# Three unread full-height products per step in the scores of a two-layer vision tower

## The chip, the core and the metric

The kernel runs on one core of one Trainium2 chip. The metric is the device time of one launch in microseconds (us), lower is better. A core has a matrix engine (TensorE, PE in the rows; its weight loads are listed apart as PEld), a vector engine (VectorE, DVE), a scalar engine (ScalarE, ACT), GpSimd (POOL) and queues that move data (SP issues them). Each engine works through its own list of instructions in order, and they wait for one another through semaphores. TensorE's products go to PSUM, here four tiles named `unit` of 128 rows by 2 banks of 512 columns.

## The reference, cut to what matters

Four images become 256 tokens each of width 256, plus a class token (257 tokens). Then come two layers; the part that the change touches is the attention of the first:

```
b, s, _ = x.shape                      # 4, 257
q = (x @ wq.T)...; k = (x @ wk_a.T @ wk_b.T)...; v = (x @ wv_a.T @ wv_b.T)...   # 16 heads of 16
q = _apply_decoupled_rope(q, cosf, sinf, DROPE)
k = _apply_decoupled_rope(k, cosf, sinf, DROPE)
scores = jnp.einsum('bhqd,bhkd->bhqk', q, k) / np.float32(np.sqrt(HD))
attn = jax.nn.softmax(scores, axis=-1)
out = jnp.einsum('bhqk,bhkd->bhqd', attn, v)
out = out.transpose(0, 2, 1, 3).reshape(b, s, NH * HD)
return out @ wo.T
```

After it come a gated FFN, a second (linear) attention and a mixture of eight experts plus a shared one. Layer norms stand ahead of each. All inputs and outputs are float32.

## The kernel before

Tokens are laid out in 3 blocks of `TC` = 86 (`TP` = 258 columns, the last one spare). Float32 numbers are split in a high and a low part of a faster type; the helper `exact` (lines 536 to 540) makes one float32 product of three products of full height, 128 rows, on lines L538, L539 and L540. Nearly every other layer's work runs through it, and the queries, keys, values, output product and FFN of the attention do.

The scores are made in 8 rounds `i`, two per image, each of 12 steps `n`. A step has two sorts of products, each a pair that runs in the upper and the lower half of the array, since it uses 48 or 50 rows only:

- `p1` (L634): the scores of two heads, 86 queries by 258 keys. VectorE takes their maximum (`mx`, L1205) and so frees the tile.
- `p2` (L651), 18 steps later: the same scores the other way round, with two more rows that subtract the maximum. ScalarE takes the exponential (`P`, L956) and frees the tile.

After every second `p2` or so comes `pv` (L661): four products of `P` with the values, in four strips of 32 columns of the array, in float32 proper, so that the trace has 8 records of it. Two tiles' worth of a half round end with a chain of VectorE, ScalarE and GpSimd (`den` L1217, `dln` L901, `rec` L903, `dre` L1088 and L1224, `of` L1227) before their PSUM bank comes free. Once per round the maxima are transposed (`mT`, L642) and moved into a row of `Qst` by DMA.

The order of all this is a list of due times (`AT`, `timetable`), sorted by `walk`, and every engine goes through the same list. Within it the work of other parts, such as the queries of later images (`q`, `lat`, `k`, `v`), the output product (`wo`), the FFN (`r`, `fk`, `kv`) and layer norms, stands between steps of the scores. `p1` of rounds 1 to 7 runs from about 75 to 224 us of the profile, `p2` of rounds 1 to 7 to 269 us. From 408 us on the experts fill TensorE alone.

Large tiles go round a ring of three (`psum[n % 3]`) which `p1`, `p2` and the other parts share. `unit(step)` first waits until the tile's reader of three uses ago is done, then hands the tile out:

```
ring, n = RING_NO[...]
before = n - (2 if ring else 3)
if before >= 0: pe.wait_ge(v_free or a_free, ...)
return unit_of(step)
```

A product of `p1` or `p2` writes columns 0 to 257 of each of the tile's two banks; columns 258 to 511 are not written and not read. `Woh` holds the high part of the weights of the output product and is written by ScalarE's L854 at 66 us, which raises `w_hi`.

Of the kernel before, what the change touches and what calls it, by code (L numbers as in the profile page):

```python
# [29 lines left out]
TP = 258  # L30
# [179 lines left out]
def tower(nc, xp, w_tok, rows, cls_rows, consts, weights, experts, out):  # L210
    ctx = ExitStack()

    def sb(where, name, shape, dt=F32):
        return where.enter_context(nc.sbuf_tensor(name, shape, dt))
# [90 lines left out]
    Woh = sb(g2, "Woh", [128, 4 * D], F32R)  # L305
# [47 lines left out]
    n = (size1 - 2 * n_f + sizeA - 4 * EXPERT) // EXPERT  # L353
# [30 lines left out]
    def unit_of(step):  # L384

        ring, n = RING_NO[step[0:3] if step[0] == "pv" else step]
        return psum[3][:, n % 2:n % 2 + 1, :] if ring else psum[n % 3]
# [5 lines left out]
    def sem(name):  # L393
        return ctx.enter_context(nc.semaphore(name))
# [8 lines left out]
    w_hi, w_lo = sem("weights_high"), sem("weights_low")  # L403
# [119 lines left out]
    def _(pe):  # L523
        def unit(step):

            ring, n = RING_NO[step[0:3] if step[0] == "pv" else step]
            before = n - (2 if ring else 3)
            if before >= 0:
                last = RINGS[ring][before]
                if last[0] in V_STEPS:  # L530
                    pe.wait_ge(v_free, FREE_NO[last] + 1)
                else:
                    pe.wait_ge(a_free, A_NO[last] + 1)
            return unit_of(step)
# [20 lines left out]
        def tok(t):  # L555
            return slice(TC * t, TC * t + TC)

        def flat(u):
            return u[:, :, :].rearrange("p b n -> p (b n)")

# [7 lines left out]
        def token_major(u, lh, ll, name, halves=2):  # L568

            for t in range(NC):  # L570
                for c in range(halves):
                    ins = exact(flat(u)[0:TC, D * t:D * t + D], lh[:, c, tok(t)], ll[:, c, tok(t)],
                                *w(name, c), c == 0, c == halves - 1)
            return ins
# [9 lines left out]
        for step in walk():  # L584
            kind = step[0]
            if kind == "tok":
                b = step[1]
                pe.wait_ge(s_xp[b], 16)
                u = unit(step)
                for t in range(NC):  # L590
                    for k in range(NC):
                        ins = pe.matmul(flat(u)[0:TC, D * t:D * t + D], xps[:, k, b, tok(t)], wts[:, k, :],  # L592
                                        start=k == 0, stop=k == NC - 1)
                ins.then_inc(v_full, 1)
            elif kind in ("xt", "xf"):
# [4 lines left out]
                u = unit(step)  # L600
                transposes(u, xn[:, b % 2]).then_inc(v_full if kind == "xt" else a_full, 1)
            elif kind == "lat":
                b = step[1]
                u = unit(step)
# [3 lines left out]
            elif kind == "q":  # L608
# [4 lines left out]
                u = unit(step)  # L613
                feature_major(u, "q0", XTh[:, b % 2], XTl[:, b % 2]).then_inc(a_full, 1)
            elif kind == "k":
                b = step[1]
                pe.wait_ge(v_free, FREE_NO["lat", b] + 1)
                u = unit(step)
                feature_major(u, "k0", lath[:, b % 2:b % 2 + 1], latl[:, b % 2:b % 2 + 1], 1).then_inc(a_full, 1)
            elif kind == "v":  # L620
                b = step[1]
                u = unit(step)
                token_major(u, lath[:, b % 2:b % 2 + 1], latl[:, b % 2:b % 2 + 1], "v0", 1).then_inc(a_full, 1)
            elif kind == "p1":
                _, i, n = step
                if n == 0:
                    pe.wait_ge(s_stk[i % NS], 128 * (i // NS + 1))
                    if i < NS:
                        pe.wait_ge(s_set, 4)
                        pe.wait_ge(s_fill, 1)  # L630
                u = unit(step)
                for j in range(2):
                    heads = slice(64 * j, 64 * j + 3 * HD)
                    ins = pe.matmul(u[0:TC, j, 0:TP], Qst[i % NS][heads, n % 4, tok(n // 4)],  # L634
                                    Kst[i % NS][heads, n % 4, :], start=True, stop=True)
                ins.then_inc(v_full, 1)
            elif kind == "mT":
                i = step[1]
                pe.wait_ge(v_free, FREE_NO["p1", i, 11] + 1)
                u = unit(step)  # L640
# [3 lines left out]
            elif kind == "p2":  # L644
                _, i, n = step
                if n == 0:
                    pe.wait_ge(s_mrow[i % NS], 64 * (i // NS + 1))
                u = unit(step)
                for j in range(2):
                    t, pair, heads = n % 6 // 2, 2 * (n // 6) + n % 2, slice(64 * j, 64 * j + 3 * HD + 2)  # L650
                    ins = pe.matmul(u[0:TC, j, 0:TP], Kst[i % NS][heads, pair, tok(t)], Qst[i % NS][heads, pair, :],  # L651
                                    start=True, stop=True)
                ins.then_inc(a_full, 1)
            elif kind == "pv":
                _, i, g, t = step
                b = i // 2
                pe.wait_ge(a_free, A_NO["p2", i, 6 * g + 2 * t + 1] + 1)
                u = unit(step) if t == 0 else unit_of(step)
# [7 lines left out]
            elif kind == "wo":  # L666
                b = step[1]
                pe.wait_ge(o_lo, 4 * b + 4)
                u = unit(step)
                token_major(u, oh, ol, "o0", 4).then_inc(v_full, 1)  # L670
            elif kind in ("r", "fk"):
# [5 lines left out]
                u = unit(step)  # L677
# [5 lines left out]
            elif kind == "kv":  # L683
                b = step[1]
                pe.wait_ge(ka_lo, b + 1)
                u = unit(step)
                token_major(u, kah, kal, "fv").then_inc(v_full, 1)
            elif kind in ("q1", "k1", "v1"):
# [5 lines left out]
                u = unit(step)  # L694
# [4 lines left out]
            elif kind in ("qe", "ke"):  # L699
                b, n = step[1], int(kind == "ke")  # L700
# [4 lines left out]
                u = unit(step)  # L705
# [4 lines left out]
            elif kind == "kT":  # L710
                b = step[1]
                pe.wait_ge(a_free, A_NO["ke", b] + 1)
                u = unit(step)
                for t in range(NC):
                    for c in range(2):
                        ins = pe.transpose(flat(u)[0:TC, D * t + 128 * c:D * t + 128 * c + 128],
                                           q1e[:, b % 2, 1, c, tok(t)], cc("ident"))
                ins.then_inc(a_full, 1)
            elif kind == "kvm":
                b = step[1]  # L720
                pe.wait_ge(a_free, A_NO["kT", b] + 1)
                u = unit(step)
# [6 lines left out]
            elif kind == "z":  # L729
                b = step[1]  # L730
                pe.wait_ge(a_free, A_NO["qe", b] + 1)
                u = unit(step)
# [3 lines left out]
            elif kind == "o":  # L736
                b = step[1]
                pe.wait_ge(v_free, FREE_NO["kvm", b] + 1)
                u = unit(step)
# [3 lines left out]
            elif kind == "wo1":  # L743
                b = step[1]
                pe.wait_ge(o1_lo, b + 1)
                u = unit(step)
                token_major(u, o1h[:, b % 2], o1l[:, b % 2], "o1").then_inc(v_full, 1)
            elif kind == "xx":
                b = step[1]
                pe.wait_ge(v_free, FREE_NO["wo1", b] + 1)  # L750
                u = unit(step)
                transposes(u, X[:, b]).then_inc(a_full, 1)
            elif kind == "gl":
# [4 lines left out]
                u = unit(step)  # L758
# [3 lines left out]
            elif kind == "gate":  # L762
                b = step[1]
                pe.wait_ge(a_free, A_NO["gl", b] + 1)
                u = unit(step)
# [3 lines left out]
            elif kind == "cwT":  # L769
                b = step[1]  # L770
                pe.wait_ge(cw_ok, b + 1)
                u = unit(step)
# [3 lines left out]
            elif kind == "expert":  # L776
                _, b, e = step
                n = (NE + 1) * b + e
# [48 lines left out]
    def _(act):  # L827
# [9 lines left out]
        for step in walk():  # L837
            kind = step[0]
            if kind == "split":
                p = step[1]  # L840
                n, hi, _, _ = piece(p)
                act.wait_ge(s_stage[p % 2], 16 * (p // 2 + 1))
                if p == 0:
# [11 lines left out]
            elif kind in ("tokd", "st"):  # L855
# [4 lines left out]
                act.activation(rst0[:, n, :], lnv[:, n, :], ACT.Exp, scale=-0.5).then_inc(rst0_ok, 1)  # L860
            elif kind == "ln":
                _, s, b = step
                n = ST_NO["st", s, b]
                if ln_before(step):
# [9 lines left out]
                ins.then_inc(xn_ok, 1)  # L874
            elif kind == "xt":
                _, s, b = step
                act.wait_ge(v_full, V_NO[step] + 1)
                if s == 0 and b >= 2:
# [607 lines left out]
```

## Time and profile before

| | |
|---|---|
| median of 3 runs | 584.9 us (584.14 to 585.53) |
| the profiled execution's own time | 584.17 us |
| its span, first to last instruction | 582.4 us |
| TensorE busy | 463.4 us (80%), 3252 products |
| VectorE busy | 329.4 us (57%) |
| ScalarE busy | 231.0 us (40%) |
| GpSimd busy | 126.4 us (22%) |
| mean granted clock of TensorE | 0.799 of full speed |

The granted clock takes two values here, 0.5 (1.2 GHz) and 1.0 (2.4 GHz). A value between them in a stretch is a mix of the two in time. A product's row shows when it began; its duration includes the way through the array, so the distance from one start to the next is what a product costs in a row of them. "Busy" counts those durations, merged.

### The profile page before, as it was taken

What the parts mean: (1) busy time and instruction counts of PE and PEld (TensorE: products, weight loads), DVE (VectorE), ACT (ScalarE), POOL (GpSimd) and SP (SyncE); (2) the same over time, 40 slices, a digit from 0 to 9 for tenths busy, and PEclk for the clock granted to TensorE, in tenths of its full rate; (3) what the DMA queues carried; (4) which work ended last, traced back from release to release, by engine and by line L of the source; (5) the groups of instructions that cost most, each with busy time, mean ns of one, the idle gap of its engine ahead of it and who ended that gap; (6) DMA issues with size and microseconds to landing.
All of it is one profiled execution on the core that took longest, in us unless ns stands there. A gap on an engine that the chain in (4) does not pass through costs nothing.

```text
span 582.4 us, 8524 instructions
## 1 busy us (share of the span) xinstructions
PE 463.4 (80%) x3252; PEld 371.2 (64%) x3252; DVE 329.4 (57%) x666; ACT 231.0 (40%) x453; POOL 126.4 (22%) x216
## 2 busy tenths in 40 slices
PE   4377478879789789775779988453899999999996
PEld 2255254347236235553769977342799999999995
DVE  1633745644753665646532746756697556656664
ACT  1322135455445566474377485422341211121111
POOL 3531502113213331312231144302461000000000
PEclk9877555558656656877869999775899999999999
DMA  8344603113211110000010011011130000000000
GB/s 228 88 104 116 167 16 75 56 55 75 56 52 40 49 55 2 2 0 1 1 55 1 2 54 56 0 56 54 53 112 1 19 2 0 19 1 2 20 1 19
DMA packets 12617, 25.70 MB, mean 44 GB/s; under 512 B 2096, under 2 KB 8784, under 8 KB 12576
## 3 DMA queue, kind: packets, MB, share of 16 engines
q1 hardware_dynamic: 12576, 25.15, 15.3%
q8 instruction: 26, 0.43, 0.3%
q14 instruction: 15, 0.12, 0.1%
HBM read 19.73 MB, written 5.28 MB: 43 GB/s over the span
## 4 chain that ended last, share of the span: by engine, by line
PE 63%; DVE 22%; ACT 7%; issue 4%; POOL 2%; DMA 1%; DVEq 0%; SPq 0%; ACTq 0%; POOLq 0%
PE unit L538 15%; PE unit L539 14%; PE unit L540 14%; PE unit L661 6%; PE unit L634 3%; DVE mx L1205 3%; PE unit L592 3%; DVE st L1127 3%; ACT xn L872 2%; PE unit L651 2%; PE unit L565 2%; DVE ehh L1135 1%; DVE X L1236 1%; DVE ehl L1136 1%; DVE xm L1248 1%
## 5 line engine op out<-in xcount | busy, mean ns | idle before, releaser
L1205 DVE TENSOR_REDUCE mx<-unit 86x2 f32<-86x514 f32 x96 | 63.4, 687 | 35.2 <-PE unit L634 34.4
L1028 ACT ACTIVATE es<-unit,cst 128x258 f32<-128x258 f32 x72 | 30.3, 473 | 123.1 <-PE unit L540 123.1
L538 PE MATMUL unit<-XMh,We 128*128 128x258 f32 x256 | 72.5, 283 | 0.2 <-ACT es L1028 0.2
L539 PE MATMUL unit<-XMl,We 128*128 128x258 f32 x256 | 72.2, 282 | 0.0
L540 PE MATMUL unit<-XMh,We 128*128 128x258 f32 x256 | 72.1, 282 | 0.0
L956 ACT ACTIVATE P<-unit 86x516 f32<-86x516 f32 x96 | 54.9, 587 | 26.6 <-PE unit L651 26.2
L634 PE MATMUL unit<-Kst,Qst 48*86 48x258 f32 x192 | 43.8, 463 | 14.9 <-DVE mx L1205 5.3
L1364 DVE SCALAR_TENSOR_TENSOR eg<-unit,cst,es 128x258 f32<-128x258 f32 x64 | 28.1, 481 | 46.8 <-PE unit L540 46.4
L661 PE MATMUL unit<-P,Vt 86*32 86x258 f32 (+1 forms) x384 | 47.1, 579 | 7.1 <-DVE of L1227 5.4
L634 PEld LDWEIGHTS unit<-Kst,Qst 48*86 48x86 f32 x192 | 20.1, 212 | 50.7 <-ACT P L956 24.1
L651 PE MATMUL unit<-Qst,Kst 50*86 50x258 f32 x192 | 40.1, 419 | 13.7 <-DVE mx L1205 8.7
L539 PEld LDWEIGHTS unit<-XMl,We 128*128 128x128 f32 x256 | 48.5, 189 | 0.0
L538 PEld LDWEIGHTS unit<-XMh,We 128*128 128x128 f32 x256 | 48.2, 188 | 0.4 <-issue 0.4
L540 PEld LDWEIGHTS unit<-XMh,We 128*128 128x128 f32 x256 | 48.4, 189 | 0.0
L538 PE MATMUL unit<-ehh,We 128*128 128x258 f32 x128 | 36.6, 286 | 3.2 <-DVE ehl L1136 3.2
L651 PEld LDWEIGHTS unit<-Qst,Kst 50*86 50x86 f32 x192 | 21.0, 217 | 27.9 <-DVE mx L1205 10.8
L858 ACT ACTIVATE lnv<-mv,eps 86x3 f32<-86x3 f32 x20 | 5.9, 296 | 76.7 <-DVE mv L1130 76.7
L539 PE MATMUL unit<-ehl,We 128*128 128x258 f32 x128 | 36.1, 282 | 0.0
L540 PE MATMUL unit<-ehh,We 128*128 128x258 f32 x128 | 36.1, 282 | 0.0
L1074 POOL TENSOR_TENSOR We<-stage,We 128x1536 fp32r<-128x1536 f32 x8 | 28.3, 3537 | 28.5 <-ACT We L854 28.5
L565 PE MATMUL unit<-cst,xn 86*128 86x86 f32 x96 | 14.4, 306 | 23.8 <-ACT xn L872 21.7
L565 PEld LDWEIGHTS unit<-cst,xn 86*128 86x128 f32 x96 | 11.6, 187 | 28.2 <-ACT xn L872 18.6
(231 smaller groups left out, 1171.5 us busy)
## 6 DMA issues: line engine op xcount, KB each, us to landing
stage<-experts SPq DMA_DIRECT2D x9, 768.0 KB, 4.2
qk_scratch<-qh SPq DMA_DIRECT2D x16, 129.0 KB, 2.5
qk_scratch<-ql SPq DMA_DIRECT2D x16, 129.0 KB, 2.5
Qst<-qk_scratch SPq DMA_DIRECT2D x16, 129.0 KB, 2.6
Kst<-qk_scratch SPq DMA_DIRECT2D x16, 129.0 KB, 2.6
stage<-weights SPq DMA_DIRECT2D x3, 512.0 KB, 3.6
xps<-patches SPq DMA_DIRECT2D x4, 338.6 KB, 10.8
Qst<-qk_scratch SPq DMA_DIRECT2D x16, 64.5 KB, 2.6
```

The costliest lines, as they stand in the source:

```text
L538: pe.matmul(dst, lh, rh, start=first, stop=False)
L539: pe.matmul(dst, lh, rl, start=False, stop=False)
L540: return pe.matmul(dst, ll, rh, start=False, stop=last)
L565: ins = pe.transpose(u[:, c, tok(t)], src[:, t, 128 * c:128 * c + 128], cc("ident")[0:TC, 0:TC])
L634: ins = pe.matmul(u[0:TC, j, 0:TP], Qst[i % NS][heads, n % 4, tok(n // 4)], Kst[i % NS][heads, n % 4, :], start=True, stop=True)
L651: ins = pe.matmul(u[0:TC, j, 0:TP], Kst[i % NS][heads, pair, tok(t)], Qst[i % NS][heads, pair, :], start=True, stop=True)
L661: ins = pe.matmul(u[32 * j:32 * j + 32, 0, 0:TP], Vt[b % 2][0:kn, t, 8 * (i % 2) + 4 * g + j, :], P[0:kn, g, 4 * t + j, :], start=t == 0, ...
L956: act.activation(P[:, g, k:k + 2, :], u[0:TC, :, 0:TP], ACT.Exp, scale=HD ** -0.5).then_inc(a_free, 1)
L1028: ins = act.activation(es[:, n % 2, m], UP_A[:, m, 0:TP], ACT.Silu, bias=cst[:, a:a + 1])
L1074: pool.tensor_tensor(lo, stage[:, p % 2, 0:n], hi[:, 0:n].bitcast(F32), ALU.subtract).then_inc(w_lo, 1)
L1205: dve.tensor_reduce(mx[:, i % 2, n // 4, n % 4::4], u[0:TC, :, 0:T], AX, ALU.max).then_inc(v_free, 1)
L1364: ins = dve.scalar_tensor_tensor(g[:, m], UP_B[:, m, 0:TP], cst[:, a:a + 1], es[:, n % 2, m], ALU.add, ALU.mult)
```

## The change

A new helper `keep_busy(u, n)` issues `n` products of 128 rows by 128 weight columns (`Woh[:, 0:128]`) with 252 moving columns (`Woh[:, 0:252]`). They write columns 258 to 509 of bank 0 or 1 of the tile that was just handed out, which nothing reads. In rounds 1 to 7 it is called with 2 ahead of each `p1` and with 1 ahead of each `p2`, after the wait for the tile and ahead of the step's own pair. That is 84 x 3 = 252 products. Ahead of the first of them TensorE waits for `w_hi` to reach 2, which is the write of `Woh`. Line numbers after line 557 grow by 5, after 634 by up to 9 and after 649 by 11.

```
+        def keep_busy(u, n):
+
+            for k in range(n):
+                pe.matmul(u[:, k % 2, TP:TP + 252], Woh[:, 0:128], Woh[:, 0:252], start=True, stop=True)
+
...
-                u = unit(step)
+                if i == 1 and n == 0:
+                    pe.wait_ge(w_hi, 2)
+                u = unit(step)
+                if i >= 1:
+                    keep_busy(u, 2)
                 for j in range(2):
                     heads = slice(64 * j, 64 * j + 3 * HD)
                     ins = pe.matmul(u[0:TC, j, 0:TP], Qst[i % NS][heads, n % 4, tok(n // 4)],
...
                 u = unit(step)
+                if i >= 1:
+                    keep_busy(u, 1)
                 for j in range(2):
                     t, pair, heads = n % 6 // 2, 2 * (n // 6) + n % 2, slice(64 * j, 64 * j + 3 * HD + 2)
```

TensorE's list at the end of round 2 of `p1`, in a stretch that holds nothing but scores, before (L634 is `p1`, L642 the transposes of the maxima, L651 `p2`, L661 `pv`):

```order
L634 MATMUL unit<-Kst,Qst 86x258 x2
L642 MATMUL unit<-cst,mx 8x86 x3
L651 MATMUL unit<-Qst,Kst 86x258 x2
L661 MATMUL unit<-P,Vt 32x258 x4
L634 MATMUL unit<-Kst,Qst 86x258 x2
L651 MATMUL unit<-Qst,Kst 86x258 x2
L661 MATMUL unit<-P,Vt 32x258 x4
```

and the same place now (L561 is the new helper, L643 `p1`, L651 the transposes, L662 `p2`, L672 `pv`):

```order
L561 MATMUL unit<-Woh 128x252 x2
L643 MATMUL unit<-Kst,Qst 86x258 x2
L651 MATMUL unit<-cst,mx 8x86 x3
L561 MATMUL unit<-Woh 128x252
L662 MATMUL unit<-Qst,Kst 86x258 x2
L672 MATMUL unit<-P,Vt 32x258 x4
L561 MATMUL unit<-Woh 128x252 x2
L643 MATMUL unit<-Kst,Qst 86x258 x2
L561 MATMUL unit<-Woh 128x252
L662 MATMUL unit<-Qst,Kst 86x258 x2
L672 MATMUL unit<-P,Vt 32x258 x4
```

Nothing changes places; each pair has gained one or two products of full height ahead of it. The same on TensorE in round 1, where the queries of image 1 (L538 to L540) stand between two steps and `p2` is still that of round 0, without an addition:

```order
 L539 MATMUL unit<-XTl,W0h 128x258
 L540 MATMUL unit<-XTh,W0l 128x258
-L634 MATMUL unit<-Kst,Qst 86x258 x2
-L651 MATMUL unit<-Qst,Kst 86x258 x2
-L634 MATMUL unit<-Kst,Qst 86x258 x2
-L651 MATMUL unit<-Qst,Kst 86x258 x2
+L561 MATMUL unit<-Woh 128x252 x2
+L643 MATMUL unit<-Kst,Qst 86x258 x2
+L662 MATMUL unit<-Qst,Kst 86x258 x2
+L561 MATMUL unit<-Woh 128x252 x2
+L643 MATMUL unit<-Kst,Qst 86x258 x2
+L662 MATMUL unit<-Qst,Kst 86x258 x2
```

The other engines' lists are the same as before.

## Rows read from the trace of the kernel before

**Rows 1.** Windows of all engines, 75 to 269 us; the columns stand in the first row.

```profile
core 0: us, PE busy (x) PEld busy (x) DVE busy (x) ACT busy (x) POOL busy (x), PEclk, DMA share, GB/s
75.00:269.00 194.00, 159.74 (x1062) 91.78 (x1061) 108.43 (x222) 102.59 (x198) 41.74 (x67) 0.64 0.14 39
```

**Rows 2.** Windows with other work, then with scores alone (150.30, 191.30).

```profile
71.10:77.90 6.80, 6.14 (x31) 4.66 (x29) 4.57 (x9) 0.92 (x3) 0.50 (x1) 0.50 0.30 91
129.90:133.30 3.40, 3.40 (x32) 2.51 (x31) 2.51 (x6) 3.03 (x6) 1.86 (x2) 1.00 0.16 36
150.30:174.20 23.90, 20.54 (x137) 8.32 (x139) 14.25 (x29) 11.87 (x23) 4.12 (x8) 0.50 0.22 59
191.30:225.00 33.70, 27.53 (x173) 11.83 (x174) 24.31 (x50) 21.68 (x41) 11.35 (x16) 0.55 0.14 45
```

**Rows 3.** The chain of waits: start us, us, what; the transposes of rounds 1 and 2.

```profile
95.69 0.59 PE unit L642 x3
113.46 0.59 PE unit L642 x3
```

**Rows 4.** Timeline of ACT and PE: start us, us, engine, line, operation, around the new wait.

```profile
66.10 1.04 ACT L854 ACTIVATE Woh<-stage 128x1024 fp32r<-128x1024 f32 x1
...
75.17 0.73 PE L634 MATMUL unit<-Kst,Qst 48*86 48x258 f32 x4
```

**Rows 5.** Timeline of PE, 1.2 GHz.

```profile
86.11 0.42 PE L539 MATMUL unit<-XTl,W0h 128*128 128x258 f32 x1
86.32 0.42 PE L540 MATMUL unit<-XTh,W0l 128*128 128x258 f32 x1
86.67 0.51 PE L634 MATMUL unit<-Kst,Qst 48*86 48x258 f32 x2
...
87.97 0.51 PE L651 MATMUL unit<-Qst,Kst 50*86 50x258 f32 x2
88.41 0.58 PE L538 MATMUL unit<-XTh,W0h 128*128 128x258 f32 x1
88.79 0.42 PE L539 MATMUL unit<-XTl,W0h 128*128 128x258 f32 x1
```

**Rows 6.** Timeline of PE, 1.2 GHz, a stretch of scores alone.

```profile
155.15 1.09 PE L661 MATMUL unit<-P,Vt 85*32 85x258 f32 x8
156.16 0.51 PE L634 MATMUL unit<-Kst,Qst 48*86 48x258 f32 x2
156.47 0.42 PE L651 MATMUL unit<-Qst,Kst 50*86 50x258 f32 x2
156.69 0.41 PE L634 MATMUL unit<-Kst,Qst 48*86 48x258 f32 x2
```

**Rows 7.** Timeline of PE, 2.4 GHz.

```profile
130.13 0.28 PE L651 MATMUL unit<-Qst,Kst 50*86 50x258 f32 x2
130.34 0.64 PE L661 MATMUL unit<-P,Vt 85*32 85x258 f32 x8
130.91 0.35 PE L634 MATMUL unit<-Kst,Qst 48*86 48x258 f32 x2
131.10 0.33 PE L651 MATMUL unit<-Qst,Kst 50*86 50x258 f32 x2
131.36 0.39 PE L538 MATMUL unit<-XTh,W0h 128*128 128x258 f32 x1
131.59 0.29 PE L539 MATMUL unit<-XTl,W0h 128*128 128x258 f32 x1
131.71 0.28 PE L540 MATMUL unit<-XTh,W0l 128*128 128x258 f32 x1
...
133.15 0.28 PE L540 MATMUL unit<-W0h,latl 128*86 128x256 f32 x1
133.36 0.35 PE L634 MATMUL unit<-Kst,Qst 48*86 48x258 f32 x2
```

**Rows 8.** Windows of line L538 alone, first and last of six at 1.2 GHz.

```profile
75.00:129.80 54.80, 6.99 (x15) 4.54 (x15) 0.50 0.19 50
...
242.50:256.10 13.60, 2.15 (x5) 1.32 (x6) 0.50 0.00 1
sum 140.00, PE 18.53 PEld 11.54; mean PE 3.09 PEld 1.92
```

**Rows 9.** Windows of line L661 alone, first and last of the same six.

```profile
75.00:129.80 54.80, 11.96 (x88) 2.26 (x88) 0.50 0.19 50
...
242.50:256.10 13.60, 4.35 (x32) 0.83 (x32) 0.50 0.00 1
```

**Rows 10.** Timeline of PE: two blocks of nine full-height products, first and last of each.

```profile
71.20 0.51 PE L538 MATMUL unit<-W0h,lath 128*86 128x256 f32 x1
...
73.00 0.41 PE L540 MATMUL unit<-W0h,latl 128*86 128x256 f32 x1
...
75.83 0.51 PE L538 MATMUL unit<-W0h,lath 128*86 128x256 f32 x1
...
77.63 0.41 PE L540 MATMUL unit<-W0h,latl 128*86 128x256 f32 x1
```

**Rows 11.** Timeline of PE and DVE around the output product of image 1.

```profile
189.49 0.28 PE L540 MATMUL unit<-Woh,ol 128*86 128x256 f32 x1
189.80 0.95 DVE L1236 TENSOR_TENSOR X<-X,unit 86x768 f32<-86x768 f32 x1 [5.89 <-PE unit L540]
190.78 1.08 DVE L1127 BATCH_NORM_STATS2 st<-X 86x6 f32<-86x256 f32 x3
192.98 0.35 PE L651 MATMUL unit<-Qst,Kst 50*86 50x258 f32 x2 [1.82 <-DVE mx L1205]
```

**Rows 12.** Timeline of PE, the last `p2`.

```profile
268.69 0.35 PE L651 MATMUL unit<-Qst,Kst 50*86 50x258 f32 x2 [2.45 <-ACT P L956]
```

## The prediction

> **What bounds the kernel now.** I read three things, in this order: the windows of the stretch where additions are made, to see how busy each engine is there and at which clock; the distances between starts of products in the timeline, to see what a product costs at either clock and next to which neighbour; and the waits in that stretch, to see how much of an added product would fall into idle time.
>
> The additions lie between 75 and 269 us. There TensorE is busy 159.74 of 194 us at a mean granted clock of 0.64; VectorE is busy 108 and ScalarE 103 us [rows 1]. A mean of 0.64 between 0.5 and 1.0 says that 28% of the stretch ran at 2.4 GHz. The part with scores alone ran at 0.50 although TensorE was busy for 20.54 of 23.90 us, and so, nearly, did a second one of 33.7 us [rows 2]. The clock was 1.00 in 129.90 to 133.30, right behind the queries of an image and with more full-height products in it. So in this kernel products of 48 and 50 rows do not bring the clock up, and runs of products of 128 rows do. A round of 12 steps takes 17.77 us there (95.69 to 113.46), 1.48 us a step [rows 3]. TensorE sets most of it, with (23.90 - 20.54) / 16 = 0.2 us a step of waiting for others in the first of the two stretches of scores. 194 - 159.74 = 34.3 us is all the idle time that TensorE has in the stretch.
>
> **The change, part by part.** The new wait on the weights costs nothing: `Woh` is written from 66.10 to 67.14 us, and the waiting instruction stands at 75 us [rows 4]. No DMA, no instruction of another engine and no order changes. What is left is 252 products and what they do to the clock.
>
> *Price of one addition at 1.2 GHz.* In a row of its like a full-height product costs 0.21 us (86.11 to 86.32). Between pairs it does not stand in such a row. A pair to a full-height product takes 0.44 us (87.97 to 88.41), the first of these to the second 0.38, a full-height one to a pair 0.35 (86.32 to 86.67) [rows 5]. Two additions between `p2` and `p1` thus take 0.44 + 0.38 + 0.35 = 1.17 us where 0.22 stood (156.47 to 156.69), that is 0.95 more. One between `p1` and `p2` takes 0.44 + 0.35 = 0.79 in place of 0.31 (156.16 to 156.47), 0.48 more [rows 6]. Together 1.43 us a step, against 3 x 0.21 = 0.63 if only the columns counted. The 0.44 had a wait in it perhaps, so 1.43 is the upper end and 0.63 the lower; I take 1.43, because these are the rows with the same neighbours.
>
> The Trainium skill has the reason in "TensorEngine Tiling (Array Packing)", section Key Properties: going from one tiling of the array to another drains it. The trace agrees with a drain of 0.13 us or more at each such border (0.35 against 0.21). By the skill's rule the additions would make four borders in a step where there were none between `p1` and `p2`.
>
> *Price at 2.4 GHz.* A pair to a full-height product 0.26 (131.10 to 131.36), first to second 0.23, full height to a pair 0.21 (133.15 to 133.36), a pair to a pair 0.19 (130.91 to 131.10). Two additions cost 0.26 + 0.23 + 0.21 - 0.19 = 0.51, one costs 0.26 + 0.21 - 0.19 = 0.28, together 0.79 a step [rows 7]. The lower end is the distance in a row of them, 0.12 (131.59 to 131.71), 0.36 a step.
>
> *What a full clock gives back.* In the 140 us between 75 and 269 that ran at 1.2 GHz there are 43 products of L538 (15 in the first window, 5 in the last of six), so 129 with L539 and L540 [rows 8]; each would save 0.21 - 0.12, some 0.10 with the rounding, 12.9 us. A `pv` takes 1.01 us (155.15 to 156.16) at the low and 0.57 (130.34 to 130.91) at the high clock, 0.44 less; their records in the same six windows are 288 (88 in the first, 32 in the last), 8 for each, so 36 of them and 16 us [rows 9]. `p1` to `p2` goes from 0.31 to 0.19 and `p2` to what follows from 0.35 or 0.22 to 0.21: about 0.26 a step [rows 6, 7], and 140 / 194 of 84 steps, 60, are at the low clock: 16 us. In all 45 us, if the clock were full throughout.
>
> *Does it stay full?* In scores alone a step at the full clock would take 1.48 - 0.26 (pairs) - 0.22 (half a `pv`) - 0.2 (idle) + 0.79, with some waiting left close to 1.6 us, with three full-height products in it. Rows for both answers exist. For: 129.9 to 133.3 was at 1.00 and kept it into the next stretch. Against: from 71.10 to 77.90 there were 18 full-height products in 6.8 us with pairs between them [rows 10], and the clock stayed 0.50 [rows 2]. A step at 1.2 GHz would take 1.48 + 1.43 less its idle 0.2, about 2.7 us, for three additions, which is thinner still. So I hold that additions alone do not bring the clock up from 0.5 but may keep it up for a while. What breaks it is a stall like the one behind each output product: VectorE adds it to X and takes statistics (0.95 + 1.08 us), and TensorE sits idle for 1.82 us until `mx` [rows 11], and just behind it the stretch of scores alone begins, which then has nothing to bring the clock up again until the next full-height run.
>
> *Sum for the likeliest case.* Of the 84 steps I let 36 be at 1.2 GHz (of about 51 in the three stretches of scores alone, 92 to 126, 150 to 174 and 191 to 222 us, at 1.48 us or somewhat more each) and 48 at 2.4 GHz. Added: 36 x 1.43 = 51.5 and 48 x 0.79 = 37.9, 89.4 us. Given back: the 129 full-height products entirely (12.9, since they stand in the parts that come up), and half of the 32 for `pv` and pairs, 29 us in all. Hidden in TensorE's 34.3 us of idle time: 25, as most waits are for engines that are ahead once TensorE is slower, while the stalls behind layer norms stay. Net 89.4 - 29 - 25 = +35 us. The profiled execution took 584.2 us (582.4 of span and 1.8 around it), 0.7 below the median, so the new time is **619 us**. Without the cover of the idle time it would be 644.
>
> **The rivals.**
>
> 1. *The clock stays up everywhere, and the additions still cost their borders.* Added 84 x 0.79 = 66; given back 45; hidden 15, because a quicker TensorE waits for VectorE's and ScalarE's chains as often as now. Net +6, **590 us**. For it: the three additions a step; against: the 1.82 us stalls, and that the first round of `p1` has only two.
> 2. *Faster: the clock stays up and the additions cost no more than in a row of their like.* The mechanism is that the weights of an addition are loaded during the pair ahead of it, so a border costs nothing. Added 252 x 0.12 = 30, given back 45, nothing hidden: -15, **569 us**. The point from which it decides is a price per step below 45 / 84 = 0.54 us at full clock throughout. For it: TensorE has 34 us of idle time to put some of it in. Against: all of the borders in [rows 5] and [rows 7].
> 3. *The additions never bring or hold the clock where it is low now.* Cold everywhere in the 84 steps: 84 x 1.43 = 120, less 34 of idle: +86, **670 us**. For it: 18 of 18 full-height products between 71 and 78 us brought nothing. Against: long runs of full-height products do bring it up, as just ahead of 129.90 [rows 2], and still will.
>
> Rival 2 is near what the Trainium skill would give. "TensorE: Matmul & The Clock Gate", Part 1, says that sustained activity of TensorE releases the throttle and that a busy engine runs at full clock. By that rule alone the scores would already be at 2.4 GHz, being 86% busy; the trace disagrees (0.50 in [rows 2]). With its price per product, columns over clock and a small floor, an estimate from that page is 0.11 us an addition and 28 us in all, close to rival 2's 30.
>
> **How the numbers follow.** Likeliest case 0.50, around 619 (600 to 640 by 20 to 50 cold steps and by the lower price of a border). Rival 1 0.18, a tenth of it below the time of before. Rival 2 0.18. Rival 3 0.12, mostly with some gain, 645 to 670. About 0.2%, 1.2 us, is what a measurement of this kernel can tell. Faster: rival 2 and a little of rival 1, 0.20. Same: 0.03. Slower: 0.77. The range of 8 in 10 reaches into rival 2 and most of rival 3: 576 to 655 us; the likeliest case alone is 600 to 640.
>
> **What would show it.** In the profile after, the granted clock between 75 and 269 us: near 0.75 in my case, 0.95 or more in rivals 1 and 2, below 0.65 in rival 3. The distances around the new line's products: 0.44 or 0.35 at the low and 0.26 to 0.21 at the high clock if the borders cost what I say, 0.21 and 0.12 if not. The end of the last `p2`, now at 269 us [rows 12], should come at 300 or so, and all behind it should be as it was. The length of a round of scores alone: 17.8 us now, some 32 in a cold and 19 in a warm stretch. I would be wrong most plainly if the stretches behind the output products kept 1.00, or if a step at full clock took under 1.3 us.

## The result

| | before | after |
|---|---|---|
| median, us | 585.21 (584.14 to 586.42, 4 runs) | 647.4 (643.51 to 652.44, 4 runs) |
| ratio | | 1.1067, 95% interval 1.0965 to 1.1168 |
| span of the profiled execution, us | 582.4 | 650.6 |

The change makes the kernel 62 us slower, by the medians. The forecast was 619 us in a range of 576 to 655. The direction and the price of the additions held, but the loss was nearly twice what was forecast (+62 for +35): the time is outside the 600 to 640 of the likeliest case and inside the 645 to 670 of rival 3. Medians are over all executions, ratios over those in the faster of the two states in which a kernel can run.

The page of the kernel after, first its parts 1 and 2 (busy times, then the span in 40 slices with the granted clock), then its costliest group that is new:

```profile
PE 556.5 (86%) x3504; PEld 430.8 (66%) x3504; DVE 330.1 (51%) x666; ACT 234.4 (36%) x453; POOL 128.3 (20%) x216
...
PE   4464999999999999997967799974368999999996
...
PEclk9687586569555575559578799995679999999999
...
L561 PE MATMUL unit<-Woh 128*128 128x252 f32 x252 | 103.4, 475 | 5.4 <-DVE mx L1216 2.8
```

The same two lines of the kernel before:

```profile
PE   4377478879789789775779988453899999999996
PEclk9877555558656656877869999775899999999999
```

TensorE's first line is full of nines in the scores (slices 5 to 18), where the kernel before had mostly sevens and eights, and the clock has eleven fives where it had eight. So TensorE is busier and no quicker. The windows of the stretch with additions, from the first to behind the last `p2`, answer [rows 1]:

```profile
core 0: us, PE busy (x) PEld busy (x) DVE busy (x) ACT busy (x) POOL busy (x), PEclk, DMA share, GB/s
73.00:336.00 263.00, 252.12 (x1315) 150.68 (x1317) 110.85 (x223) 106.55 (x200) 43.59 (x69) 0.63 0.11 29
```

263 us stand where 194 stood, which is the whole loss of the profiled execution (69 of 68; what is behind it is the same length within 2 us). TensorE's busy time grew by 252.12 - 159.74 = 92.4 us, its idle time shrank from 34.3 to 10.9 us, 23.4 less, and 92.4 - 23.4 = 69. The mean granted clock was 0.63, and 0.64 before.

The last `p2` (answers [rows 12]) begins 66.8 us later than it did:

```profile
335.44 0.51 PE L662 MATMUL unit<-Qst,Kst 50*86 50x258 f32 x2
```

A step of scores alone at the low clock, PE's timeline (answers [rows 6]; L643 is `p1`, L662 `p2`, L672 `pv`, L561 an addition):

```profile
174.37 1.09 PE L672 MATMUL unit<-P,Vt 85*32 85x258 f32 x8
175.38 0.79 PE L561 MATMUL unit<-Woh 128*128 128x252 f32 x2
176.11 0.51 PE L643 MATMUL unit<-Kst,Qst 48*86 48x258 f32 x2
176.55 0.58 PE L561 MATMUL unit<-Woh 128*128 128x252 f32 x1
177.06 0.51 PE L662 MATMUL unit<-Qst,Kst 50*86 50x258 f32 x2
177.51 0.79 PE L561 MATMUL unit<-Woh 128*128 128x252 f32 x2
178.23 0.51 PE L643 MATMUL unit<-Kst,Qst 48*86 48x258 f32 x2
```

`p1` to `p1` takes 2.12 us (176.11 to 178.23): 0.44 to the addition, 0.51 to `p2`, 0.45 to the two additions, 0.72 to `p1`. No row here shows a wait for another engine. Before, the same path was 0.31 + 0.22. At the high clock, ahead of the stall behind the output product of image 0 (answers [rows 7, 11]):

```profile
159.83 0.35 PE L643 MATMUL unit<-Kst,Qst 48*86 48x258 f32 x2
160.11 0.38 PE L561 MATMUL unit<-Woh 128*128 128x252 f32 x1
160.42 0.35 PE L662 MATMUL unit<-Qst,Kst 50*86 50x258 f32 x2
160.72 0.50 PE L561 MATMUL unit<-Woh 128*128 128x252 f32 x2
161.15 0.35 PE L643 MATMUL unit<-Kst,Qst 48*86 48x258 f32 x2
162.90 0.58 PE L561 MATMUL unit<-Woh 128*128 128x252 f32 x1 [1.40 <-DVE mx L1216]
```

1.32 us from `p1` to `p1`. Then come 1.40 us of idle time, and from 162.90 on the durations are those of the low clock. Windows on both sides of this stall:

```profile
142.20:162.70 20.50, 19.30 (x147) 13.52 (x147) 10.46 (x25) 8.80 (x20) 4.75 (x5) 1.00 0.23 54
162.80:227.40 64.60, 64.50 (x279) 34.53 (x280) 22.16 (x44) 21.56 (x40) 10.54 (x16) 0.50 0.10 26
```

For 64.6 us TensorE had 0.1 us of idle time and stayed at 1.2 GHz. Two such stretches more, of 40.8 and 57.8 us, stand in the trace.

What a border is can be read from the weight loads (PEld). Each starts here together with its own product (176.55 and 177.06 above), and not during the product ahead of it:

```profile
176.55 0.29 PEld L561 LDWEIGHTS unit<-Woh 128*128 128x128 f32 x1 [0.23 <-issue]
177.06 0.22 PEld L662 LDWEIGHTS unit<-Qst,Kst 50*86 50x86 f32 x2 [0.22 <-issue]
```

### The profile page after: what moved, and what is told of

It is laid out like the page before. It is cut to its first block, busy times and chain, and to the rows that moved or that the text cites. A ratio compares the mean times of both kernels' runs of the same rounds, so it can differ in the third digit from the quotient of the medians.

```text
span 650.6 us, 9028 instructions
## 1 busy us (share of the span) xinstructions
PE 556.5 (86%) x3504; PEld 430.8 (66%) x3504; DVE 330.1 (51%) x666; ACT 234.4 (36%) x453; POOL 128.3 (20%) x216
## 4 chain that ended last, share of the span: by engine, by line
PE 75%; DVE 16%; ACT 4%; issue 3%; POOL 1%; DMA 1%; DVEq 0%; SPq 0%; ACTq 0%; POOLq 0%
PE unit L538 14%; PE unit L561 12%; PE unit L540 12%; PE unit L539 12%; PE unit L672 6%; PE unit L662 5%; PE unit L643 5%; DVE st L1138 2%; PE unit L597 2%; ACT xn L883 2%; PE unit L570 2%; DVE ehh L1146 1%; DVE mx L1216 1%; DVE X L1247 1%; DVE ehl L1147 1%
## 5 line engine op out<-in xcount | busy, mean ns | idle before, releaser
L1216 DVE TENSOR_REDUCE mx<-unit 86x2 f32<-86x514 f32 x96 | 65.2, 690 | 99.6 <-PE unit L643 99.0
L561 PE MATMUL unit<-Woh 128*128 128x252 f32 x252 | 103.4, 475 | 5.4 <-DVE mx L1216 2.8
L561 PEld LDWEIGHTS unit<-Woh 128*128 128x128 f32 x252 | 60.7, 278 | 54.8 <-issue 24.7
L538 PE MATMUL unit<-XMh,We 128*128 128x258 f32 x256 | 72.5, 283 | 0.7 <-ACT es L1039 0.7
L540 PE MATMUL unit<-XMh,We 128*128 128x258 f32 x256 | 72.1, 282 | 0.0
L643 PE MATMUL unit<-Kst,Qst 48*86 48x258 f32 x192 | 45.8, 475 | 8.7 <-DVE mx L1216 5.3
L538 PEld LDWEIGHTS unit<-XMh,We 128*128 128x128 f32 x256 | 48.2, 188 | 0.9 <-issue 0.9
L540 PEld LDWEIGHTS unit<-XMh,We 128*128 128x128 f32 x256 | 48.4, 189 | 0.0
L672 PE MATMUL unit<-P,Vt 86*32 86x258 f32 (+1 forms) x384 | 45.8, 566 | 2.8 <-DVE of L1238 2.3
L662 PE MATMUL unit<-Qst,Kst 50*86 50x258 f32 x192 | 43.8, 453 | 0.0
L538 PE MATMUL unit<-ehh,We 128*128 128x258 f32 x128 | 36.7, 287 | 5.1 <-DVE ehl L1147 5.1
L643 PEld LDWEIGHTS unit<-Kst,Qst 48*86 48x86 f32 x192 | 19.6, 201 | 28.7 <-issue 14.7
L1099 POOL TENSOR_TENSOR dre<-den,rec 128x258 f32<-128x258 f32 x16 | 13.1, 818 | 123.0 <-ACT rec L914 123.0
L540 PE MATMUL unit<-ehh,We 128*128 128x258 f32 x128 | 36.1, 282 | 0.0
```

The costliest lines, as they stand in the source:

```text
L538: pe.matmul(dst, lh, rh, start=first, stop=False)
L540: return pe.matmul(dst, ll, rh, start=False, stop=last)
L561: pe.matmul(u[:, k % 2, TP:TP + 252], Woh[:, 0:128], Woh[:, 0:252], start=True, stop=True)
L672: ins = pe.matmul(u[32 * j:32 * j + 32, 0, 0:TP], Vt[b % 2][0:kn, t, 8 * (i % 2) + 4 * g + j, :], P[0:kn, g, 4 * t + j, :], start=t == 0, ...
L1216: dve.tensor_reduce(mx[:, i % 2, n // 4, n % 4::4], u[0:TC, :, 0:T], AX, ALU.max).then_inc(v_free, 1)
```

## The experiments

Two theories of the price stood against each other. "Borders": a full-height addition between pairs of half the array's height costs the change of tiling on both sides more than its columns. "Columns": it costs TensorE's time for its columns. Beside them stood the question of what the clock answers to. All ratios are to the kernel before on the same chip.

| run | additions ahead of `p1` / `p2` | median, us | ratio (interval) | PEclk in the stretch |
|---|---|---|---|---|
| before | none | 585 to 586 | 1 | 0.64 |
| after | 2 / 1, 128 rows | 647.4 | 1.1067 (1.0965 to 1.1168) | 0.63 |
| e1 | 2 / 1, pairs of 64 rows | 581.9 | 0.9916 (0.9889 to 0.9944) | 0.84 |
| e2 | 2 / 1, 128 rows, 16 columns | 637.7 | 1.0907 (1.0823 to 1.099) | 0.61 |
| e3 | 0 / 3, 128 rows | 630.8 (1 run) | | 0.64 |
| e4 | 4 / 2, 128 rows | 673.6 (1 run) | | 0.72 |
| e5 | 2 / 1, pairs of 34 rows | 605.7 | 1.0362 (1.0296 to 1.0429) | 0.66 |
| e6 | 2 / 1, pairs of 64 rows, 16 columns | 606.0 | 1.0368 (1.0301 to 1.0435) | 0.62 |
| e7 | 1 / 1, pairs of 64 rows | 596.7 | 1.0208 (1.0137 to 1.0278) | 0.66 |
| e8 | 3 / 2, pairs of 64 rows | 578.8 | 0.9865 (0.9809 to 0.9921) | 0.94 |
| e9 | 4 / 3, pairs of 64 rows | 583.5 | 0.9959 (0.9925 to 0.9993) | 0.98 |
| e10 | e8, and 2 ahead of `p2` of round 0 | 580.8 | 0.9899 (0.9863 to 0.9934) | 0.93 |
| e11 | e1, and `p2` of 64 rows | 579.2 | 0.9871 (0.9818 to 0.9925) | 0.82 |
| e12 | e8, and `p2` of 64 rows | 574.9 | 0.9828 (0.9782 to 0.9873) | 0.95 |

**e1: the additions in the tiling of the scores' pairs.**

```
-                pe.matmul(u[:, k % 2, TP:TP + 252], Woh[:, 0:128], Woh[:, 0:252], start=True, stop=True)
+                for j in range(2):
+                    half = slice(64 * j, 64 * j + 64)
+                    pe.matmul(u[:, j, TP:TP + 252], Woh[half, 0:128], Woh[half, 0:252], start=True, stop=True)
```

> Each full-height addition becomes a pair of 64-row products (rows 0 to 63 into bank 0, rows 64 to 127 into bank 1), which is the tiling that the scores' own pairs have. Same columns, same rows in all, no change of tiling between an addition and its neighbours from the scores. Theory 'borders' (most of an addition's price is the change of tiling on both sides): an addition costs about 0.22 us at the low clock as a pair beside a pair did before, so 84 x 0.66 = 55 us if cold throughout, less the idle 34, and less what the clock gives back: 585 to 605 us, about 50 below the changed kernel. Theory 'columns' (what counts is TensorE's time for the columns): as the changed kernel, 647 us.

It took 581.9 us, 65 us less than the changed kernel, 0.8% faster than the kernel before and below the 585 to 605 us that I had put down. Its timeline at the low clock, of the same sort as above (L563 an addition, L645 `p1`, L664 `p2`):

```profile
152.14 0.79 PE L563 MATMUL unit<-Woh 64*128 64x252 f32 x4
152.73 0.42 PE L645 MATMUL unit<-Kst,Qst 48*86 48x258 f32 x2
152.95 0.41 PE L563 MATMUL unit<-Woh 64*128 64x252 f32 x2
153.16 0.42 PE L664 MATMUL unit<-Qst,Kst 50*86 50x258 f32 x2
```

`p1` to `p2` takes 0.43 us (152.73 to 153.16) with an addition between them, where it took 0.31 without one and 0.95 with the full-height one: 0.12 more in place of 0.64. The two ahead of `p1` take 0.59 (152.14 to 152.73) in place of 0.73. The weights of `p2`, whose product starts at 153.16, are now loaded from 152.95 on, 0.21 us ahead, and those of the addition at 152.95 from 152.74 on, so the loads overlap with the products ahead of them again:

```profile
152.74 0.33 PEld L563 LDWEIGHTS unit<-Woh 64*128 64x128 f32 x2
152.95 0.26 PEld L664 LDWEIGHTS unit<-Qst,Kst 50*86 50x86 f32 x2
```

The same columns and rows without a border cost 0.71 us a step where the change paid 1.37. "Columns" falls here. The second half of the gain is in the clock: the windows of e1 behind its own stall after an output product show it come back by itself, in scores alone, which the changed kernel did not do in 64.6 us:

```profile
147.70:157.70 10.00, 10.00 (x82) 6.74 (x77) 4.64 (x9) 4.37 (x9) 1.53 (x3) 0.50 0.28 81
157.90:188.50 30.60, 26.91 (x311) 18.57 (x311) 20.15 (x43) 17.40 (x35) 9.28 (x14) 1.00 0.16 45
```

**e2: 16 columns in place of 252**, 128 rows as in the change.

```
-                pe.matmul(u[:, k % 2, TP:TP + 252], Woh[:, 0:128], Woh[:, 0:252], start=True, stop=True)
+                pe.matmul(u[:, k % 2, TP:TP + 16], Woh[:, 0:128], Woh[:, 0:16], start=True, stop=True)
```

> The 252 additions keep their place, their 128 rows and 128 weight columns, but have 16 moving columns in place of 252. Theory 'borders': at 1.2 GHz an addition loses only its 236 columns (0.20 us), 50 us of 252 in all, while about 1.0 us a step stays; the clock is as in the kernel before or lower: 620 to 640 us. Theory 'columns': nearly nothing is left, 585 to 592 us.

637.7 us, in the range of "borders" and 46 us or more above what "columns" gives. The timeline shows what is left when the columns are gone:

```profile
201.84 0.60 PE L561 MATMUL unit<-Woh 128*128 128x16 f32 x2
202.37 0.51 PE L643 MATMUL unit<-Kst,Qst 48*86 48x258 f32 x2
202.81 0.38 PE L561 MATMUL unit<-Woh 128*128 128x16 f32 x1
203.12 0.51 PE L662 MATMUL unit<-Qst,Kst 50*86 50x258 f32 x2
```

`p1` to `p2` with an addition of 16 columns between them is 0.75 us (202.37 to 203.12), with one of 252 it was 0.95, without one 0.31. So of the 0.64 that an addition costs there, 0.20 is its columns and 0.44 the borders and whatever a further product costs by itself, which e6 below shows to be small there. 94% fewer columns took back 10 of 62 us.

**e3: one block in a step in place of two.** `keep_busy(u, 2)` ahead of `p1` is gone, `keep_busy(u, 1)` ahead of `p2` is `keep_busy(u, 3)`.

> All three additions of a step stand ahead of p2 and none ahead of p1: the same products, but one block of full height in a step in place of two. Theory 'borders': two changes of tiling a step fewer in the stretches of scores, 0.35 to 0.5 us a step, 84 steps: 30 to 40 us less than the changed kernel, 607 to 620 us. Theory 'columns': 647 us as the changed kernel.

630.8 us in one run, 17 less than the changed kernel and 13 less than the lowest of its runs. The sign is that of "borders", the size half of what I had put down. The rows, at the low clock:

```profile
194.42 0.52 PE L660 MATMUL unit<-Qst,Kst 50*86 50x258 f32 x2
194.73 0.42 PE L641 MATMUL unit<-Kst,Qst 48*86 48x258 f32 x2
195.07 1.00 PE L561 MATMUL unit<-Woh 128*128 128x252 f32 x3
196.01 0.52 PE L660 MATMUL unit<-Qst,Kst 50*86 50x258 f32 x2
```

`p2` to `p2` is 1.59 us for three additions against 2.12 in the change, so the saving per step of scores alone (0.5) was right. Where a full-height part or a `pv` stood next to a block anyway, there was no border to save, which I had not counted out; that this is the whole of the rest is argued, not shown.

**e4: twice the additions** (`keep_busy(u, 4)` and `keep_busy(u, 2)`).

> Twice the additions, 4 ahead of p1 and 2 ahead of p2. The three more stand in a row with their like. If the clock stays as in the changed kernel: 3 x 0.21 us a step more at 1.2 GHz, 84 steps, about +45: 690 to 700 us. If, as my theory of the clock has it, too little full-height work is what leaves it low, more of it holds the clock at 1.0 through the stretches of scores: a step then takes about 1.32 + 0.28 + 3 x 0.12 = 2.0 us in place of 2.81, and the whole is at or below the changed kernel, 610 to 650 us, with a granted clock above 0.9 in the scores.

673.6 us in one run: between the two cases. The clock did come up, to 0.72, and held from 82.6 to 157.5 us, then it fell and stayed down for the next 61 us, in which TensorE was busy throughout, as windows show:

```profile
82.60:157.50 74.90, 72.30 (x561) 50.01 (x560) 37.70 (x74) 35.45 (x68) 12.02 (x15) 1.00 0.20 51
157.70:218.90 61.20, 61.20 (x268) 37.55 (x266) 16.94 (x34) 15.37 (x30) 5.47 (x11) 0.50 0.09 27
```

So more full-height work does hold the clock, through stretches where the change had lost it, but it does not bring it back from 0.50 in scores alone, and its own price is above what it gives.

**e5: height.** e1 with 34 rows in each half (`slice(64 * j, 64 * j + 34)`).

> As e1_half_pairs, but each half has 34 rows in place of 64, so the two cover 68 of the array's 128 rows with the same 252 columns, the same places and the same tiling. Theory 'height' (the clock rises and holds by how many rows the products fill, which is why pairs of 48 rows left it at 0.50 in the kernel before): the granted clock in the scores falls from e1's 0.84 to 0.70 to 0.75, and the time goes up by 8 to 15 us, 590 to 597 us. Rival 'columns in time' (the number of columns alone counts): as e1, 582 us with 0.84.

605.7 us, with a clock of 0.66 (e1: 0.84) from the same number of instructions and columns. So the clock answers to rows filled. Rows are not the whole of it: the changed kernel fills the same rows with the same columns as e1 and had 0.63, over a stretch that its borders made longer. The time was 9 us above the forecast, as the clock fell further than I thought.

**e6: pairs with nothing to do for the clock.** e1 with 16 columns.

> As e1_half_pairs with 16 moving columns in place of 252: the instructions and their order are left, and the clock gets nothing from them. Theory: no change of tiling, so a pair costs its weight load and issue, 0.10 to 0.15 us at the low clock, 25 to 38 us over 252, of which the idle 34 us hide two thirds; the clock stays at the 0.64 of the kernel before: 590 to 600 us. So e1's gain is the clock's. Rival (e1's gain has nothing to do with the clock, the pairs only shift the timing of the engines against each other): 580 to 584 us.

606.0 us, with 0.62. Two kernels with the same list of instructions as e1, one short of rows and one short of columns, are both 24 us slower than e1, so its gain over the kernel before is the clock's. The 20 us by which e6 is above the kernel before are the price of 252 pairs of instructions with no border and next to no columns. That is more than I had allowed them (4 to 14 us). Its timeline at the low clock shows a step of scores alone (L563 an addition; its two pairs ahead of the last `p1` are left out):

```profile
165.46 0.49 PE L645 MATMUL unit<-Kst,Qst 48*86 48x258 f32 x2
165.75 0.22 PE L563 MATMUL unit<-Woh 64*128 64x16 f32 x2
165.82 0.49 PE L664 MATMUL unit<-Qst,Kst 50*86 50x258 f32 x2
...
166.39 0.49 PE L645 MATMUL unit<-Kst,Qst 48*86 48x258 f32 x2
```

Beside e2 this separates the border from the cost of issuing one more product. Between `p1` and `p2` 16 columns without a border add 0.05 us to the 0.31 (165.46 to 165.82), where e2's with borders added 0.44. `p1` to `p1` takes 0.93 us here and 1.72 in e2 (205.94 to 207.66), where the kernel before took 0.53.

**e7, e8, e9: how many.** One and one, three and two, four and three pairs.

> As e1_half_pairs with one pair ahead of p1 in place of two. If e1's clock of 0.84 is held with a margin, the 84 pairs left out save 84 x 0.11 to 0.22 us less idle time, 5 to 10 us: 573 to 577 us. If the third pair is needed to hold the clock through the scores, it falls towards 0.75 and the time is 582 to 590 us. I take the second to be likelier, 583.

> As e1_half_pairs with three pairs ahead of p1 and two ahead of p2. The two more cost 168 x 0.11 us at the full clock, 18 us, less what idle time hides, and hold the clock longer: from 0.84 to over 0.9, which gives back 6 to 10 us. 583 to 592 us, so slightly slower than e1 and about the kernel before.

> As e8_three_two with four and three pairs of 64 rows. e8 held 0.94 between 74 and 261 us, so little is left for the clock to give, 3 us at most; 168 more pairs cost 0.12 us each at the full clock, 20 us, of which the idle time left (17 us) hides less than half. 582 to 592 us, slower than e8. If the time still falls, the stretch was short of full-height work even then.

e7 is worse than both e1 and nothing at all: 596.7 us. Its windows show why, with e8's and e9's:

```profile
74.00:281.00 207.00, 187.76 (x1411) 122.33 (x1409) 111.66 (x224) 105.14 (x203) 43.04 (x69) 0.66 0.14 38
```

```profile
74.00:261.00 187.00, 170.40 (x1911) 125.33 (x1911) 111.76 (x225) 105.80 (x204) 43.02 (x70) 0.94 0.15 41
```

```profile
74.00:264.00 190.00, 177.63 (x2225) 138.62 (x2223) 109.48 (x222) 103.00 (x196) 41.46 (x64) 0.98 0.15 41
```

With too few, the clock stays at 0.66 and the price is paid for nothing; I had put 583 as the likelier for e7 and missed by 14. Three and two lift it to 0.94, and TensorE is only 3 us busier than in e1 (167.24 us) although it does 168 pairs more. Beyond that the clock has little left to give, and 168 more pairs cost 7 us of busy time: e9's 583.5 us is in its forecast range. e8 was forecast at 583 to 592 us, slightly slower than e1, and its median of 578.8 is below both; the intervals of e8 and e1 overlap, and they ran on different chips, so which is faster stays open.

**e10: round 0 as well.**

> As e8_three_two, and the p2 of round 0 has its two pairs as well, 24 more between 83 and 105 us. The clock of e8 was low in part of 74 to 90 us. 24 x 0.12 = 3 us of cost at the full clock against 2 to 5 us back from a clock that rises earlier: 575 to 580 us, within 3 us of e8 either way.

580.8 us, just above the forecast; ratio 0.9899 to e8's 0.9865: the two can't be told apart.

**e11 and e12: `p2` itself with 64 rows.** Rows 50 to 63 of each half are zero in `Qst` by a memset, so the result stays the same.

```
-                    t, pair, heads = n % 6 // 2, 2 * (n // 6) + n % 2, slice(64 * j, 64 * j + 3 * HD + 2)
+                    t, pair, heads = n % 6 // 2, 2 * (n // 6) + n % 2, slice(64 * j, 64 * j + 64)
...
+        for n in range(NS):
+            ins = pool.memset(Qst[n][:, :, :].bitcast(F32), 0.0)
```

> As e1_half_pairs (two and one pairs), and p2 itself uses 64 rows in place of 50, with zeros in the 14 more (one memset of Qst on GpSimd at the start). Its columns and its time are the same. Theory 'height': p2 then fills 128 rows in place of 100 for nothing, the clock goes from 0.84 to 0.87 to 0.92 and the time falls by 2 to 6 us, 576 to 580 us. Rival (rows of zeros or of other products than the additions do nothing for the clock): 582 us, as e1.

> As e8_three_two with p2 of 64 rows as in e11. The clock was 0.94 already, so 0 to 3 us: 575 to 579 us.

579.2 and 574.9 us. Both medians are 3 to 4 us below their partners e1 and e8, e11's in the forecast range and e12's at its lower end, but the intervals overlap, the partners ran on other chips, and in e11's profile the clock was 0.82, not above e1's 0.84. So that rows of zeros in `p2` help the clock is not shown. It may be that rows filled with zeros don't count; no run with other numbers in those rows tells. e12, ratio 0.9828 (0.9782 to 0.9873), has the lowest median of this study and beats both the kernel before and the changed one; against e8 it stays open. The runs of e10 scatter more than those of the kernel before (574.5 to 582.8 in those that its ratio uses, against 582.7 to 588.0), so differences of 3 us between them stay open.

## Why the prediction was right, and where it was off

*What bounds the stretch.* Right. TensorE's own list sets the pace, and more so now: 252 of 263 us busy.

*The price of an addition.* Right in kind and close in size. At the low clock the step has 0.44, 0.51, 0.45 and 0.72 us in its order, 1.59 more than before without a `pv`. The way into an addition is the 0.44 of [rows 5], so that had no wait in it; the way from one addition back to a pair is 0.51 and not 0.35. Behind a `pv` there is no border to pay on that side, as it takes 1.01 us to what follows either way, and the additions cost 0.73 + 0.64 = 1.37. I had 1.43. At the high clock it was 1.32 - 0.38 = 0.94; I had 0.79. The sum of it all was 89 us in the forecast. Measured, the busy time grew by 92.4 us, and to this come some 5 us that the clock gave back, so 97. That 89 and 97 lie so close is in part luck: by the forecast's own prices the 63 low and 21 high steps counted below would have added 63 x 1.43 + 21 x 0.79 = 107. One thing that made additions cheaper is that some stand beside another part's full-height products: there one adds about 0.2 us at the low clock (291.05 to 291.27, then 0.34 to the pair, where 0.35 stood). e1, e2 and e6 confirm the cause: the same work without borders costs 65 us less, and the same borders without columns only 10 us less. The mechanism that rival 2 named, weights loaded during the product ahead, is seen in e1 and not in the changed kernel, whose loads start with their own products.

*The cover of the idle time.* Right: 25 us forecast, 23.4 measured.

*What a full clock gives back.* This is the term that failed: 29 us forecast, about 5 measured. I had let the clock come up in all stretches with other parts' full-height products and for 48 of the 84 steps. The windows of the new line alone, at the low clock, first and last of five, with their sum:

```profile
73.00:87.50 14.50, 5.18 (x14) 3.69 (x14) 0.50 0.01 2
...
309.50:323.10 13.60, 3.20 (x6) 1.45 (x6) 0.50 0.01 1
sum 191.30, PE 85.26 PEld 49.98; mean PE 17.05 PEld 10.00
```

With 43, 67 and 60 in the three between them, 190 of the 252 additions ran at 1.2 GHz, 63 steps' worth and not 36. Of the full-height products of other parts (line L538) 33 were at the low clock, against 43 before [rows 8], 10 x 3 x 0.10 = 3 us gained; of `pv` 32 against 36 [rows 9], 1.8 us; the pairs of 63 steps against about 60, so nothing. My own argument had it that additions do not bring a low clock up in scores alone. That was right. What failed is the count of steps at the low clock, 36 of 84: the prediction took it from about 51 in scores alone and gave no reason for leaving out 15, and it let the other 33 come up. A step at the low clock is as long as forecast, 2.8 us (33.7 us a round, 186.05 to 219.76). 36 of them are 101 us of a stretch that the forecast made 194 + 35 = 229 us long; 63 are 177 of the 191.3 us above, in a stretch of 263, and that is the clock of 0.63.

*The stall.* Seen as said, at 162.90, again behind the 1.40 us of idle time that end at 233.91, and once in e1. But the first fall, at 101.3 us, came without one: there a stretch of scores whose `p2` are still round 0's, so with two additions a step and not three, lost it with 0.44 us of idle time at most in a place. So a stall is one way to lose the clock and not the condition.

*Rival 1 and rival 2* (the clock stays up) fell with 0.63. *Rival 3* (670 us, the low clock in all of the 84 steps, a chance of 0.12) is what came by the prediction's own signs: a clock below 0.65, a time between 645 and 670, and a last `p2` at 335 us where the likeliest case had 300. It was not complete, as 21 steps ran at the high clock. So the stated range held the result by its part for rival 3, and not by the likeliest case.

*The rules of the Trainium skill.* That of "TensorE: Matmul & The Clock Gate", Part 1, by which a busy engine is released, did not hold here: 64.50 us busy out of 64.60 at 0.50. That of "TensorEngine Tiling (Array Packing)", Key Properties, by which a change of tiling drains the engine, agrees with e2, where a product of 16 columns between two pairs costs 0.44 us, and with the weight loads at 176.55 and 177.06, which start only with their own products.

## What to carry to other kernels

Work that is put in for the clock alone should have the tiling of its neighbours: here it is two products of 64 rows side by side and not one of 128, for the same rows and columns at about half the price a step. And here it paid only past a certain amount: one and one pairs cost 11 us, two and one gained 4, three and two gained 7, four and three 2. Look at the distance between starts on both sides of a product of another shape before pricing it by its columns.

## What the runs showed of the hardware

The granted clock did not follow TensorE's busy time: 99.8% busy at 0.50 for 64.6 us. With the same list of instructions it followed how much of the array was used: 0.84 with pairs of 64 rows and 252 columns (e1), 0.66 with 34 rows (e5), 0.62 with 64 rows and 16 columns (e6). The changed kernel, with e1's rows and columns in other tiling, had 0.63; whether it is the lower rate at which the borders let them through that the clock answers to, no run separates.

A pair of products in the two halves of the array takes the time of one full-height product in a row of its like: 0.22 us from start to start at the low clock (152.73 to 152.95 in e1) and 0.12 at the high clock (146.69 to 146.81 in e1), against 0.21 and 0.12.

A product of 16 columns between two pairs costs 0.44 us with full height (e2) and 0.05 as a pair (e6). Where the tiling changes, the weight load starts with its own product (176.55 and 177.06 in the changed kernel); where it does not, about 0.21 us earlier (e1).
